# A score tile, then a maximum tile: a new interleaving in a two-layer attention kernel, with the sums of exponentials added two heads at a time, mostly on GpSimd

## The diff under test

The positions of the work between the steps are new: one maximum follows each score (and one extra every eighth step), instead of maxima spread evenly over the stage; q, k, values and projection are placed in tiles, with their copies out of PSUM listed at a place of their own instead of at the last matmul. The values of the second image start before the first image's steps end, and two waits are looser for it. The inversion of the denominators and the division stand two steps later (one step later after every second half). The additions still sum eight steps, now two heads in one instruction of 128x1024: 2 instructions for a step instead of 4. Up to step 85 both are on GpSimd, from step 86 one is on GpSimd and one on VectorE; so 159 of 168 are on GpSimd. Before, of the 4 one-head additions of a step 3 were on GpSimd and 1 on VectorE, and from step 88 on 2 and 2: 245 and 91.

```diff
-DEN_OF = 8
 DEN_LAG = 2
+ADD_HEADS = 2
+DEN_GROUPS = [(KT,)] * 12
...
+DEN_FIRST = [KT * x + sum(sizes[:n]) for x, sizes in enumerate(DEN_GROUPS) for n in range(len(sizes))]
+DEN_LAST = [first - 1 for first in DEN_FIRST[1:]] + [LAST - 1]
...
-    spread(0, LAST - STEPS + MAX_END, maxima(MAX_AHEAD, HALVES * MAX_UNITS))
+    n = MAX_AHEAD
+    for u in range(LAST):
+        here = [(slot + 0.5) / HG for slot in range(HG)] + ([0.95] if u % MAX_EXTRA == MAX_EXTRA - 1 else [])
+        for at in here:
+            if n <= HALVES * MAX_UNITS:
+                place(u + at, *maxima(n))
+                n += 1
...
-        start = STEPS * a - QK_AHEAD + (X_LATE if a == GROUPS else 0)
-        spread(start, start + 8, [job for i in range(4) for job in qk(a, i)])
-        place(max(start + 8, STEPS * (a - 1) + 1), ("pack", a))
+        spread_tiles(*QK_STEPS[a], tiles_qk(a))
+        place(max(QK_STEPS[a][1] + 0.5, STEPS * (a - 1) + 1), ("pack", a))
...
-    spread(LAST // 2 + 1, LAST // 2 + 1 + KT, [("v", 1, t) for t in range(KT)])
+    spread_tiles(*V_SECOND, [([("v", 1, t)], [("v_out", 1, t)]) for t in range(KT)])
...
-UNTIL = (0, .25, .25, .5, .8, 1)
+UNTIL = (.25, .5, .5, .75, 1, 1)
...
-RECIP_STEPS = 3
-PACK_STEPS = 4
+RECIP_STEPS = 5
+PACK_STEPS = 2
...
-MAX_END = 2
-QK_AHEAD = 26
-X_LATE = 1
-X_STATS, X_STATS_STEPS = 1, 9
-X_NORM_STEPS = 6
+MAX_EXTRA = 8
+QK_STEPS = {2: (0.5, 9.5), 3: (20, 32), 4: (34.5, 43), 5: (54.5, 59.5)}
+X_STATS = (0.5, 7)
+X_NORM = (10.5, 19)
+V_SECOND = (43, 50.5)
+PROJ_STEPS = ((50.5, 54.5), (60, 64))
+CONV_FROM = LAST - STEPS + 4
...
-def pool_heads(u):
-
-    return HG - 1 if u < DVE_ADDS_FROM else HG // 2
-
-
-DVE_ADDS_FROM = LAST - STEPS + DEN_OF
+def pool_adds(u):
+
+    if u in DEN_FIRST:
+        return 0
+    return (HG if u < DVE_ADDS_FROM else HG // 2) // ADD_HEADS
...
+DVE_ADDS_FROM = LAST - STEPS + 6
...
-            e.wait_ge(exp_done, u * HG + j + 1)
-            if u % DEN_OF == 1:
-                if u >= SUM_RING * DEN_OF:
-
-                    e.wait_ge(den_done, u // DEN_OF - SUM_RING + 1)
-                before = probs[:, (u - 1) % PROB_RING, j, :]
+            heads = slice(ADD_HEADS * n, ADD_HEADS * (n + 1))
+            total = probsum[:, 0, heads, :]
+            e.wait_ge(exp_done, u * HG + ADD_HEADS * (n + 1))
+            if u - 1 in DEN_FIRST:
+                if DEN_IN[u] > 0:
+
+                    e.wait_ge(den_done, DEN_IN[u])
+                before = probs[:, (u - 1) % PROB_RING, heads, :]
...
-                if t == 0 and b > 0:
-
-                    act.wait_ge(pv_done, GROUPS * STEPS * b)
+                if b > 0:
+
+                    act.wait_ge(pv_done, GROUPS * STEPS * b - KT + t + 1)
...
-                    act.wait_ge(proj_full, CT * (QC * (b - 1) + qc + 1))
+                    split = ATTN_PARTS.index((b - 1, qc, g)) + 1
+                    act.wait_ge(attn_hi_ready, split)
+                    act.wait_ge(attn_lo_ready, split)
```

More of the change, by code:

```diff
@@ L96, in window_count @@
     return (CT * b + ct) * WINDOWS_CT + w + 1
+DEN_FIRST = [KT * x + sum(sizes[:n]) for x, sizes in enumerate(DEN_GROUPS) for n in range(len(sizes))]
+DEN_LAST = [first - 1 for first in DEN_FIRST[1:]] + [LAST - 1]
+DEN_IN = [w for w, (first, last) in enumerate(zip(DEN_FIRST, DEN_LAST)) for _ in range(first, last + 1)]
 GN_LINKS = [7, 8]
@@ L106, in schedule, with maxima @@
     side = [[] for _ in range(LAST + PV_LAG)]
[L108 to L118, removed]
+    def maxima(n):
+        done = n // MAX_UNITS
+        if n == HALVES * MAX_UNITS:
+            return [("max_rows", HALVES - 1)]
+        return ([("max_rows", done - 1)] if n % MAX_UNITS == 2 and done > 0 else []) + [("smax", n // SMAX, n % SMAX)]
     def qk(a, i):
@@ L123, in stats_x, with group_norm @@
     def stats_x(b):
-        return [("stats", b, 0, part) for part in range(CT * 2)] + [("gn", b, 0, 0), ("gn", b, 0, 1)]
+        return [("stats", b, 0, part) for part in range(CT * 2)]
+    def group_norm(b, i):
+        return [("gn", b, i, 0), ("gn", b, i, 1), ("rstd", b, i), ("shift", b, i)]
     def norm_y(b):
-        return [("gn", b, 1, 0), ("gn", b, 1, 1), ("norm_weights", b)]
+        return group_norm(b, 1) + [("norm_weights", b)]
     def weigh_first(b):
@@ L132, in project, with turned @@
     def project(b, i):
-        return [("proj", b, i), ("stats", b, 1, i)]
+        return [("proj", b, i, g) for g in range(GROUPS)] + [("proj_out", b, i), ("stats", b, 1, i)]
+    def turned(b, c):
+        return [("turn", b, c), ("turn_hi", b, c), ("turn_lo", b, c)]
     def values(b, t):
-        return [("v", b, t)]
+        return [("v", b, t), ("v_out", b, t)]
     def conv(b, c):
@@ L145, in conv @@
         if c + 2 < CHUNKS:
-            jobs += [("turn", b, c + 2)]
+            jobs += turned(b, c + 2)
         jobs += [("conv", b, c)]
@@ L168, in spread, with spread_tiles, tiles_qk, tiles_proj @@
             place(first + (at + 0.5) * (last - first) / len(jobs), job)
-    order = stats_x(0)
-    order[-1:-1] = [("split_weights", i) for i in range(W_FIRST)]
+    def spread_tiles(first, last, tiles):
+        each = (last - first) / len(tiles)
+        for at, (pieces, after) in enumerate(tiles):
+            start, room = first + at * each, each - OUT_LAG * len(after)
+            for n, job in enumerate(pieces):
+                place(start + n * room / len(pieces), job)
+            last_piece = start + (len(pieces) - 1) * room / len(pieces)
+            for n, job in enumerate(after):
+                place(last_piece + (n + 1) * OUT_LAG, job)
+    def tiles_qk(a):
+        return [(qk(a, i), [("qk_hi", a, i), ("qk_lo", a, i)]) for i in range(4)]
+    def tiles_proj(b, qc):
+        return [([("proj", b, i, g) for g in range(GROUPS)], [("proj_out", b, i), ("stats", b, 1, i)])
+                for i in range(CT * qc, CT * (qc + 1))]
+    order = stats_x(0) + [("gn", 0, 0, 0)] + [("split_weights", i) for i in range(W_FIRST)] + group_norm(0, 0)[1:]
     for at in range(XN_PARTS + XN_LAG):
@@ L179, in schedule @@
     order += [("split_weights", i) for i in range(W_FIRST, len(W_PARTS))] + [("split_proj",), ("tent",)]
-    order += [("qk", 0, 2 * h + i, ct) for h in range(QC) for ct in range(CT) for i in range(2)]
+    for h in range(QC):
+        for ct in range(CT):
+            order += [("qk", 0, 2 * h + i, ct) for i in range(2)]
+        order += [(name, 0, 2 * h + i) for i in range(2) for name in ("qk_hi", "qk_lo")]
     order += [("pack", 0)]
@@ L183, in schedule @@
         order += values(0, t)
-    under = [job for t in range(V_FIRST, KT) for job in values(0, t)] + [job for i in range(4) for job in qk(1, i)]
-    ahead = maxima(0, MAX_AHEAD)
+    under = [job for t in range(V_FIRST, KT) for job in values(0, t)]
+    for i in range(4):
+        under += qk(1, i) + [("qk_hi", 1, i), ("qk_lo", 1, i)]
+    ahead = [job for n in range(MAX_AHEAD) for job in maxima(n)]
     for at, job in enumerate(ahead):
@@ L216, in schedule @@
-    spread(start - 6, start, weigh_first(0))
+    spread(X_STATS[0], X_STATS[1], second)
+    spread(X_STATS[1], X_STATS[1] + 3, group_norm(1, 0))
+    for at in range(XN_PARTS):
+        start = X_NORM[0] + at * (X_NORM[1] - X_NORM[0]) / XN_PARTS
+        place(start + 0.1, ("norm_x", 1, at))
+        place(start + 0.6, ("xn_hi", 1, at))
+        place(start + 1.1, ("xn_rest", 1, at))
+        if at == QC - 1:
+            place(start + 1.11, ("load_x", 1, 0, True))
+    spread_tiles(*V_SECOND, [([("v", 1, t)], [("v_out", 1, t)]) for t in range(KT)])
@@ L217, in schedule @@
+    for qc in range(QC):
+        at = divided(QC * (GROUPS - 1) + qc) + 0.5
+        spread(at, at + 1.5, [(name, 0, qc, g) for g in range(GROUPS) for name in ("attn_hi", "attn_rest")])
+        spread_tiles(*PROJ_STEPS[qc], tiles_proj(0, qc))
+    spread(PROJ_STEPS[1][1] + 0.5, PROJ_STEPS[1][1] + 4, norm_y(0))
+    start = CONV_FROM
+    spread(start - 5, start, weigh_first(0))
     spread(start, LAST, [job for c in range(CONV_BESIDE) for job in conv(0, c)])
@@ L224, in schedule @@
             place(end - 0.5, ("den_out", x))
-            place(divided(x) - 2, ("invert", x, 0), ("den_back", x))
+            place(divided(x) - 3, ("invert", x, 0), ("den_back", x))
         else:
-            spread(end, end + RECIP_STEPS, [("invert", x, i) for i in range(RECIP)])
+            spread(end, end + 3, [("invert", x, i) for i in range(RECIP)])
         place(divided(x), ("divide", x))
@@ L239, in step @@
             product.append(("copy_acc", done // KT))
-        den = [("den", min(summed, LAST - 1) // DEN_OF)] if (
-            summed > 0 and summed % DEN_OF == DEN_OF - 1 or u == LAST + PV_LAG - 1) else []
-        add = [("add", u)] if u < LAST and u % DEN_OF else []
+        den = [("den", DEN_IN[summed])] if summed in DEN_LAST else []
+        add = [("add", u)] if u < LAST and u not in DEN_FIRST else []
         jobs, queue = [], sorted(side[u], key=lambda entry: entry[0])
@@ L296 @@
         tiles.append((job, open_qk))
```

(92 more changed lines are left out.)

25 lines of the change are left out of this document (6 added, 19 removed).

## What the kernel has to compute

```python
def _L0_conv_ref(x, qkv_w, proj_w, proj_b):
    ...
    attn = jnp.einsum('bhnd,bhmd->bhnm', q, k) * SCALE
    attn = jax.nn.softmax(attn, axis=-1)
    out = jnp.einsum('bhnm,bhmd->bhnd', attn, v)
    ...
    out = jnp.einsum('bnc,oc->bno', out, proj_w) + proj_b
    ...
x = x + _L0_conv_ref(_gn(x), L0_conv_qkv_w, L0_conv_proj_w, L0_conv_proj_b)
x = x + _L1_conv_ref(_gn(x), L1_conv_weight_coord, L1_conv_radius, L1_conv_weights)
```

## The kernel as it stood

| what | value |
|---|---|
| median of 3 runs | 656.37 us |
| the profiled execution: its time / span of its slowest core | 652.16 us / 650.4 us |
| spans of the 8 cores | 638.3 to 650.4 us |
| granted TensorE clock, mean by core | 0.913 to 0.964 of full speed |
| busy TensorE / VectorE / ScalarE / GpSimd | 89% / 81% / 45% / 66% |
| shares of the chain that ended last | TensorE 54%, VectorE 30%, issue 7% |

### Profiler output for the unedited kernel

The page is one execution under the profiler, slowest core; times in us unless marked ns, Lnnn a source line. Parts: engine busy times, 40 slices in busy tenths (PEclk is TensorE's granted clock), DMA queues, the critical chain, the costliest instruction groups (busy, mean ns, idle before and its releaser), DMA issues.

```text
span 650.4 us, 8854 instructions; the slowest of 8 cores (638.3 to 650.4 us)
## 1 busy us (share of the span) xinstructions
PE 580.9 (89%) x2896; PEld 353.2 (54%) x2896; DVE 526.0 (81%) x845; ACT 291.1 (45%) x526; POOL 431.7 (66%) x413
## 2 busy tenths in 40 slices
PE   0689999998899999998999998887889998898997
PEld 0477545543345544453567454333335766567997
DVE  4948998798987989787686778997897968977774
ACT  1511355554555565553455643554446546511221
POOL 4500195783986889797384784795978979923650
PEclk9978888876688999997999997998889999998999
DMA  8053470006300070005300002600000010020001
GB/s 243 10 123 72 117 176 2 3 16 146 82 11 9 18 179 17 18 19 118 78 1 16 4 17 57 139 3 17 18 1 2 2 49 16 36 98 32 1 34 66
DMA packets 19490, 33.54 MB, mean 52 GB/s; under 512 B 6964, under 2 KB 8564, under 8 KB 19444
## 3 DMA queue, kind: packets, MB, share of 16 engines
q1 hardware_dynamic: 17700, 30.62, 19.3%
q10 hardware_dynamic: 1744, 2.36, 1.1%
HBM read 7.78 MB, written 3.15 MB: 17 GB/s over the span
## 4 chain that ended last, share of the span: by engine, by line
PE 54%; DVE 30%; issue 7%; DMA 3%; POOL 3%; ACT 2%; SPq 0%; DVEq 0%; ACTq 0%; POOLq 0%
DVE halfmax L1170 10%; PE score_t L766 10%; PE side L743 10%; PE acc_o L781 9%; DVE probsum L558 8%; PE side L840 6%; PE side L731 4%; PE side L715 4%; PE side L877 2%; DVE zw L601 2%; PE side L817 2%; DMA rden<-kp 1%; PE acc_d L797 1%; DMA y_first<-in_x 1%; DVE xn_lo L1147 1%
## 5 line engine op out<-in xcount | busy, mean ns | idle before, releaser
L943 ACT ACTIVATE probs<-score_t 128x512 f32<-128x512 f32 x384 | 214.7, 598 | 187.4 <-PE score_t L766 184.3
L558 POOL TENSOR_TENSOR probsum<-probsum,probs 128x512 f32<-128x512 f32 x210 | 291.8, 1421 | 8.9 <-ACT probs L943 8.8
L1170 DVE TENSOR_REDUCE halfmax<-side 128x1 f32<-128x512 f32 x384 | 245.2, 678 | 45.7 <-PE side L743 45.2
L743 PE MATMUL side<-kp,qp 96*128 96x512 f32 x384 | 165.2, 455 | 26.6 <-DVE halfmax L1170 23.0
L766 PE MATMUL score_t<-qp,kp 97*128 97x512 f32 x384 | 159.3, 456 | 5.1 <-ACT probs L943 5.0
L766 PEld LDWEIGHTS score_t<-qp,kp 97*128 97x128 f32 x384 | 76.8, 204 | 114.1 <-ACT probs L943 70.9
L743 PEld LDWEIGHTS side<-kp,qp 96*128 96x128 f32 x384 | 79.3, 207 | 79.5 <-DVE halfmax L1170 59.7
L781 PE MATMUL acc_o<-probs,v 128*32 128x512 f32 x768 | 114.3, 671 | 0.0
L558 POOL TENSOR_TENSOR probsum<-probs 128x512 f32<-128x512 f32 x35 | 49.7, 1446 | 84.6 <-ACT probs L943 47.4
L558 DVE TENSOR_TENSOR probsum<-probsum,probs 128x512 f32<-128x512 f32 x78 | 96.3, 1240 | 0.5 <-ACT probs L943 0.5
L1033 POOL TENSOR_TENSOR attn<-attn,rden 128x512 f32<-128x512 f32 x12 | 16.7, 1389 | 48.5 <-DMA rden<-kp 42.6
(11 more groups left out here) (160 smaller groups left out, 708.4 us busy)
## 6 DMA issues: line engine op xcount, KB each, us to landing
qp<-stage SPq DMA_DIRECT2D x72, 128.0 KB, 2.4
kp<-zw SPq DMA_DIRECT2D x72, 128.0 KB, 2.4
rden<-kp SPq DMA_DIRECT2D x11, 256.0 KB
attn<-in_x SPq DMA_DIRECT2D x4, 512.0 KB, 4.3
y_first<-in_x SPq DMA_DIRECT2D x3, 512.0 KB, 6.3
out_y<-y_first SPq DMA_DIRECT2D x3, 512.0 KB, 2.6
v<-in_x SPq DMA_DIRECT2D x3, 512.0 KB, 5.5
out_y<-v SPq DMA_DIRECT2D x3, 512.0 KB, 2.6
```

Of the source, the lines that this page charges most:

```text
L558: e.tensor_tensor(total, before, probs[:, u % PROB_RING, j, :], ALU.add).then_inc(done, 1)
L743: pe.matmul(ps[:], qp[0:3 * D, s, t // MT, j, t % MT * P:(t % MT + 1) * P], kp[0:3 * D, s, j, keys * QN:(keys + 1) * QN], start=True, stop ...
L943: act.activation(probs[:, u % PROB_RING, j, :], score_t[k % 2][:], ACT.Exp, scale=SCALE).then_inc(exp_done, 1)
L1170: dve.tensor_reduce(halfmax[:, half, col, keys:keys + 1], side[BANK["smax", a, k]][:], AX.X, ALU.max).then_inc(smax_read, 1)
```

## Expected

GpSimd was taken as the new limit, at 36.5 to 38.8 us per eight-step sum instead of 41.6; eleven sums give 31 to 56 us, counted as 27: 656 - 27 = 629 us, 8 times in 10 between 604 and 656.

## Timing with the edit

Slower: a run takes 4.4% more time than it did.

The changed kernel took 682.6 us (median of 4 runs, 676.6 to 685.6) against 655.4 us of the kernel before: 1.044 times as long (95% interval 1.033 to 1.056). The profiled execution took 679.7 us, the span of its slowest core is 677.9 us, and the attention steps account for the difference: from the first to the last exponential they took 492 us before and 524 us after, while the rest of the span became slightly shorter.

A forecast was written before the change was run, and what follows sets the result against it.

The forecast's parts named there:

- The price of a two-head addition on GpSimd: In the attention steps, one two-head addition on GpSimd should take 2.4 to 2.56 us.
- the stretch to 1.4 times seen before: GpSimd's one-head additions, stretched from 1.28 to 1.79 us, were taken to overlap VectorE's additions; that overlap would go away.
- The strongest slower way that was named: GpSimd's stretch stays: a pair 2.84 us, a sum 42.6 us, total 668 us; slower by over 2% given 0.12.
- That VectorE, rid of its additions, stops setting the pace: In the attention steps, VectorE loses over 90 us of additions and then needs about 4 us a step or less.
- The sum by which GpSimd is the new limit: Eight steps on GpSimd: 14 two-head additions, a division and a wait, 36.5 to 38.8 us instead of 41.6.
- the wait for the product with ones: GpSimd's wait in each eight-step sum for the product with ones, put at about 1.5 us.
- The new positions: One maximum behind each score should spare TensorE waits for a free maximum bank; no separate size given.
- TensorE's clock: With TensorE's own work, its clock should hold back part of the 31 to 56 us gain, leaving 27 us.

## Afterwards

### Why the prediction was wrong

The prediction was 629 us, between 604 and 656, by taking VectorE's additions away and letting GpSimd set a faster pace; the kernel took 682.6 us against 655.4. Ratios below are to the kernel before on the same chip, where its median was between 647 and 655 us. Point by point:

- **The price of a two-head addition on GpSimd** (2.4 to 2.56 us) was right: it took 2.38 us in the middle case and 2.40 in the mean, and the stretch to 1.4 times seen before was nearly gone. The strongest slower way that was named, every pair at 2.84 us and so 668 us, did not happen; that the time came out slower anyway has another cause.
- **That VectorE, rid of its additions, stops setting the pace** is the step that failed. The stretch of VectorE's additions from 0.67 to as much as 1.86 us was read as two additions overlapping, which goes away when VectorE's go. But VectorE's other instructions between SBUF operands stay and overlap GpSimd too. Before, such a wait was short, as VectorE was let in after one GpSimd instruction: none of its instructions in the attention steps showed more than 1.9 us, and counted over all cores VectorE came in at the end of the next GpSimd addition 638 times and was passed by twice. With all additions on GpSimd until step 85 that no longer held (117 times in, 89 times passed by): five instructions of VectorE between SBUF operands, one of them on a single element for each partition, stood 4.9 to 9.2 us behind GpSimd's chains, with the maxima behind them and TensorE behind the maxima for as much as 8.5 us. This is the main cause of the slower time. Putting the old additions back, with the new order kept, ended these waits (none over 1.9 us) and gave 655.0 us, 1.010 of the kernel before instead of 1.044. The new additions alone in the old order brought them back (up to 10.9 us) and gave 668.5 us, 1.031. And 75 VectorE instructions on one element for each partition, added to the change, brought it to 752.2 us, 1.162.
- **The sum by which GpSimd is the new limit** (36.5 to 38.8 us for eight steps) did not come about either: one of its terms, the wait for the product with ones, put at 1.5 us a sum, was 6.7 us in each of ten sums (66.7 us). That wait comes with the new order and not with the additions: it was 72.4 us in eleven sums with the old additions in the new order, and 39.5 us in seven with the new additions in the old order. It need not cost time, as the fastest kernel here (645.6 us) had 74.4 us of it. The sum also left out GpSimd's other work in the steps, 28.9 us of convolution weights above all. GpSimd's additions from the third step on took 501 us for 94 steps, 42.6 us for eight. VectorE lost some 97 us of additions (from 108.3 to 11.2 us), but its busy time fell by only 40 us (526.0 to 486.1): its other instructions took up the rest, and waiting counts as busy there.
- **The new positions** were counted only as one maximum behind each score. That gained a little once VectorE was not held up: TensorE's waits for maxima were 17.1 us with the old additions in the new order, 22.4 us before. One other position cost more than that gained: q and k of the third group of heads start at step 0.5 and need a staging buffer that the packing DMAs of the second group still read, so ScalarE, and all exponentials with it, stood 13.2 us. Moving them to steps 5 to 10 took the changed kernel from 682.6 us (1.044) to 666.9 us (1.029), and the one with the old additions from 655.0 us (1.010) to 645.6 us (0.994): about 10 us each time. This was the second cause, and it could have been read from the diff: in the order before they start at step 6, and in the trace of before the packing's 24 DMAs are issued from 75.9 to 92.5 us, while the steps begin at about 75 us.
- **TensorE's clock** was named as holding a gain back. Behind the four longest gaps the granted clock was 0.50, in one place for 12.3 us; its medians on the two dies fell from 0.933 and 0.959 to 0.905 and 0.921. How much of the time that is was not measured by itself.

With both losses undone, the old additions back and q and k later, the new order took 645.6 us, 0.994 (0.990 to 0.998) of the kernel before: the rest of the change is worth about 0.6%.

What stays open is why VectorE is passed by. Not by the width of the additions: with one-head additions, all on GpSimd, it was worse (693.1 us, 1.065). Not for want of short GpSimd instructions: one ahead of each addition changed nothing for the better (688.4 us, 1.062). Both the share on GpSimd and the length of VectorE's own additions have a part: with three quarters on GpSimd and VectorE's quarter cut to one column the kernel took 668.2 us (1.029), against 655.0 us (1.010) with the whole columns and 773.5 us (1.193) with one-head additions all on GpSimd beside a VectorE instruction of one column in each step.

### What to carry to other kernels

Before moving SBUF work from VectorE to GpSimd, list what VectorE still does between SBUF operands while GpSimd runs, however small, and what stands behind it in order: its cost can be that of GpSimd's unbroken run and not its own length (here 9.2 us for an instruction on one element for each partition). In this kernel the waits stayed short (no VectorE instruction over 3.2 us) where VectorE kept a quarter of the additions at full length; whether a share of that kind helps elsewhere these runs do not show, so look at the longest single wait, not at the mean or the busy share. And when work is placed earlier, check which buffer it writes and when its last reader is done, above all on an engine that works in order.

### What the runs showed of the hardware that was not expected

VectorE's wait for GpSimd is not bounded by one GpSimd instruction: 9.21 us past four two-head additions of 2.3 us, and, with one-head additions all on GpSimd, 9.76 us past eight of 1.2 us. Shortening VectorE's quarter of the additions from 512 columns to one, with GpSimd's three quarters unchanged, made the kernel slower (655.0 to 668.2 us, by ratio 1.010 to 1.029). A GpSimd addition of 1024 elements takes 2.38 us, one of 512 takes 1.28 us, so a pair in one instruction saves about 0.18 us.
